# DLRM tower with a CIN on eight cores: first operands formed on chip, new order of blocks 0 to 3, x2 on GpSimd

### What does this kernel compute?

```python
e = jnp.stack([tbl_f[ids[:, f]] for f in range(39)], axis=1)      # (1024, 39, 16)
def _cin_layer(X0, Xi, W, b):
    Wr = W.reshape(H, F0_, Fi)
    return jnp.einsum('hjk,bjd,bkd->bhd', Wr, X0, Xi) + b[None, :, None]
X0 = Xi = e
for W, b in ((W0, b0), (W1, b1), (W2, b2)):                       # H = 128
    Xi = _cin_layer(X0, Xi, W, b)
    res.append(Xi.sum(axis=2))
z = jnp.concatenate(res, axis=1)                                  # (1024, 384)
h = jnp.concatenate([z, dense_ctx], axis=1)
h = jnp.maximum(h @ W_top1 + b_top1, 0.0)
h = jnp.maximum(h @ W_top2 + b_top2, 0.0)
return h @ W_top3
```

### Which lines change?

- Super-blocks 0 and 1: five gathers (one shared by both), each row spread over its block's columns by a mask on VectorE, then brought to rows by matmuls with banded 0/1 matrices; left and right operands are formed by matmuls with 0/1 matrices into PSUM. Their DRAM round trips are gone.
- Later super-blocks: table rows are gathered, stored and read back in contiguous runs (two stores; one read for the left operand, one or two for the right, one for the rows to transpose). ScalarE copies the left operand to PSUM, and VectorE's products read it there. W0's tiles are laid out to match, with 126 instead of 120 rows.
- w1's pieces are sent between the first gathers; the splits and casts are interleaved anew. Warm-up matmuls run on zeros instead of W0.
- VectorE takes six of the ten chunks and ScalarE four; VectorE's addition of two scaled chunks is gone; x2 is made on GpSimd but for the last two blocks. Four sets of scaled buffers instead of two, three of x2; g is formed three blocks later instead of two.
- GpSimd's gathers are placed between the folds; layer 0 of super-blocks 1 to 3 is placed otherwise among the chunks.

```diff
-LAG = 2
+LAG = 3
+MADE = 2
-K0 = R_TILE * FP
+WINDOWS = FP + 2
+K0 = R_TILE * WINDOWS
-ACT_CHUNKS = [1, 3, 5, 6, 8]
+ACT_CHUNKS = [1, 3, 6, 8]
+SCALED_BUFFERS = 4
+X2_BUFFERS = 3
-GATHERS = [-(-FP // f) for f in FIELDS]
-LATE_GATHERS = [8, 4, 2, 2, 3, 3, 2]
+GATHERS = [-(-FP * b // P) for b in SUPER_B]
+LATE_GATHERS = [8, 5, 4, 4, 3, 3, 3, 2]
+FIRST_LATE = [5, 3, 0, 0, 0]
+GATHERED_BEFORE_W1 = [(0, 1), (1, 2), (2, 3), (3, 4), (4, None)]
-WARM_UPS = 7
+WARM_UPS = 5
-MULTIPLY_AFTER = {1: [[5, 5, 6, 6, 7, 7, 7]], 2: [[4, 5, 6, 8], [2, 3, 5]], 3: [[5, 7], [2, 4, 6], [4, 6]]}
+MULTIPLY_AFTER = {1: [[5, 5, 6, 6, 7, 7, 7]], 2: [[9], [1, 2, 3, 4, 5, 6]], 3: [[7, 9], [2, 4, 6], [4, 6]]}
...
+        def product_of_made(s, t):
+            nc.vector.wait_ge(right_made, RIGHTS_MADE[s][t])
+            if t == 0:
+                nc.vector.wait_ge(left_kept, s + 1)
+            bank, at = right_made_at(s, t)
+            nc.vector.tensor_tensor(tiles_of(s, t, 1), bank[0:K0, at:at + P], x_left[s][:, 0:P],
+                                    ALU.mult).then_inc(prod_ready, 1)
+        def product(s, t):
...
-            engine.tensor_tensor(prod[s % 2][:, t, 0:n], x_left[s % 2][:, 0:n], prod[s % 2][:, t, 0:n],
-                                 ALU.mult).then_inc(pool_prod_ready if s in POOL_PRODUCTS else prod_ready, 1)
+            nc.vector.tensor_tensor(tiles_of(s, t, 1), left_bank[0:K0, 0:n], tiles_of(s, t, 1),
+                                    ALU.mult).then_inc(prod_ready, 1)
...
+            sp.wait_ge(bands_made, 3)
+            for i, g in GATHERED_BEFORE_W1:
+                if g is not None:
+                    sp.wait_ge(first_gathered[g], 16)
+                load_w1(i)
...
+            def make_x2(n):
+                chains = acc[n % ACC_BUFFERS]
+                pool.wait_ge(fold_step, FOLDS * (n + 1))
+                wait(pool, g_ready, n - X2_BUFFERS + 1)
+                pool.tensor_tensor(x2[n % X2_BUFFERS][:, :], chains[:, 0, :], chains[:, 1, :], ALU.add)\
+                    .then_inc(x2_ready, 1)
...
-            def add_scaled(n):
-                dve.wait_ge(scaled_ready, len(ACT_CHUNKS) * n + 2)
-                nc.vector.tensor_tensor(scaled[n % 2][0][:, :], scaled[n % 2][0][:, :], scaled[n % 2][1][:, :],
-                                        ALU.add).then_inc(add_done, 1)
...
+            def spread_row(g):
+                dve.wait_ge(first_gathered[g], 16)
+                nc.vector.tensor_tensor(spread_rows[:, g, :, :], emb_first[:, g:g + 1, :].broadcast_to([P, BLOCK_B, D]),
+                                        same_row[:, :, :].broadcast_to([P, BLOCK_B, D]), ALU.mult)\
+                    .then_inc(rows_spread, 1)
...
+            def make_rows(s, bank):
+                for i, (g, a) in enumerate(MADE_FROM[s]):
+                    pe.wait_ge(rows_spread, g + 1)
+                    last = nc.tensor.matmul(bank[0:FP, 0:P], bands[:, a, :],
+                                            spread_rows[:, g, :, :].rearrange("p b d -> p (b d)"),
+                                            start=(i == 0), stop=(i == len(MADE_FROM[s]) - 1))
+                last.then_inc(rows_made, 1)
+            def make_left(s, bank):
+                pe.wait_ge(rows_ready, s + 1)
+                nc.tensor.matmul(bank[0:K0, 0:P], thrice[:, :, :].rearrange("p j r -> p (j r)"), x0_rows[:, s, :],
+                                 start=True, stop=True).then_inc(left_made, 1)
+            def make_right(s, t):
+                bank, at = right_made_at(s, t)
...
+                nc.tensor.matmul(bank[0:K0, at:at + P], shifted[:, t, :, :].rearrange("p j r -> p (j r)"), x0_rows[:, s, :],
+                                 start=True, stop=True).then_inc(right_made, 1)
...
                 for c in range(CHUNKS):
                     layer1_chunk(n, c)
+                    if n == 0 and c == 0:
+                        for t in range(TILES):
+                            layer0_tile(1, t)
```

More of the change, by code:

```diff
@@ L120, in dlrm_cin_tower @@
     AX = mybir.AxisListType
-    cols_dram = [nc.dram_tensor(f"x0_columns{s}", (EXT * COLS[s] // D, D), f32)[:, :] for s in range(SUPERS)]
+    cols_dram = [nc.dram_tensor(f"x0_columns{s}", ((ROW_PARTS[s] + EXTRA_PARTS) * GATHERS[s], D), f32)[:, :] for s in range(SUPERS)]
     ctx = ExitStack()
@@ L155, in dlrm_cin_tower @@
         acc = [sb(f"acc{i}", [P, CHAINS, H]) for i in range(ACC_BUFFERS)]
-        scaled = [[sb(f"scaled{i}_{a}", [P, CHUNK_J * H]) for a in range(len(ACT_CHUNKS))] for i in range(2)]
+        scaled = [[sb(f"scaled{i}_{a}", [P, CHUNK_J * H]) for a in range(len(ACT_CHUNKS))]
+                  for i in range(SCALED_BUFFERS)]
         fold = sb("fold", [P, CHUNK_J * H])
-        x2 = [sb(f"x2_{i}", [P, H]) for i in range(2)]
+        x2 = [sb(f"x2_{i}", [P, H]) for i in range(X2_BUFFERS)]
         g_all = sb("g_all", [P, GC, B])
@@ L202, in dlrm_cin_tower, with tiles_of, right_made_at @@
         block = ctx.enter_context(nc.Block())
-        def product(engine, s, t):
-            if t == 0:
-                engine.wait_ge(x_loaded[s], X_LOADED)
+        def tiles_of(s, first, count):
+            return prod[s % 2][:, first * COLS[s]:(first + count) * COLS[s]]
+        def right_made_at(s, t):
+            if s == 0:
+                return ((t_bank[2], t_bank[3], t_bank[4])[t // 2] if t < TILES - 1 else left_bank), P * (t % 2)
+            return (t_bank[2], P * t) if t < 4 else (t_bank[3], P * (t - 4))
@@ L214, in wait_product @@
         def wait_product(engine, s, t):
-            before = [r for r in range(s) if (r in POOL_PRODUCTS) == (s in POOL_PRODUCTS)]
-            engine.wait_ge(pool_prod_ready if s in POOL_PRODUCTS else prod_ready, TILES * len(before) + t + 1)
-        X_LOADED = 16 * (1 + R_TILE)
+            engine.wait_ge(prod_ready, TILES * s + t + 1)
+        X_LOADED = 16
         DIAG_LOADED = 16 * BLOCK_B
         TOP_LOADED = 16 * 7
-        STORES = {}
+        COLS_STORED = 16 * 2
         @block.sync
@@ L242, in load_x @@
-            def load_x(s):
[L245 to L249, removed]
+                at = 0
+                for parts in (ROW_PARTS[s], EXTRA_PARTS):
+                    to = cols_dram[s][at:at + parts * GATHERS[s], :].rearrange("(p g) d -> p (g d)", g=GATHERS[s])
+                    sp.dma_start(to, emb[s][0:parts, :, :].rearrange("p g d -> p (g d)")).then_inc(cols_stored[s], 16)
+                    at += parts * GATHERS[s]
@@ L250, in load_x @@
+            def load_x(s):
+                sp.wait_ge(cols_stored[s], COLS_STORED)
+                sp.wait_ge(l0_done, TILES * (s - 1))
+                cols = cols_dram[s]
+                (_, _), (one, _) = cols.ap
+                rs, n = COLS[s] * one, COLS[s]
+                left = bass.AP(tensor=cols.tensor, offset=cols.offset, ap=[[rs, WINDOWS], [0, R_TILE], [one, n]])
+                sp.dma_start(x_left[s % 2][:, 0:n], left).then_inc(left_loaded[s], 16)
                 for t, count, loaded in ((0, FIRST_TILES[s], x_loaded[s]),
@@ L251, in load_x @@
                                          (FIRST_TILES[s], TILES - FIRST_TILES[s], x_rest_loaded[s])):
[L252 to L257, removed]
+                    if count:
+                        right = bass.AP(tensor=cols.tensor, offset=cols.offset + t * rs,
+                                        ap=[[rs, WINDOWS], [TILES * rs, R_TILE], [one, count * n]])
+                        sp.dma_start(tiles_of(s, t, count), right).then_inc(loaded, 16)
@@ L259, in load_diag @@
+                if s - 2 >= MADE:
+                    sp.wait_ge(xs_ready, s - 1)
+                rows = bass.AP(tensor=cols.tensor, offset=cols.offset, ap=[[rs, FP], [one, n]])
+                sp.dma_start(x_rows[s % 2][:, 0:n], rows).then_inc(x_rows_loaded[s], 16)
+            def load_diag(first, s):
                 sp.wait_ge(xs_stored, s + 1)
-                if s >= 2:
+                sp.wait_ge(diag_zeroed, 2)
+                buffer, at = diag_at(first)
+                if s > MADE:
@@ new lines, in _ @@
+            store_cols(4)
+            load_x(4)
+            load_diag(3, 3)
+            store_cols(5)
+            load_x(5)
+            load_diag(4, 4)
+            store_cols(6)
+            load_x(6)
+            load_diag(5, 5)
+            sp.dma_start(w2[:, :, :].rearrange("p j h -> p (j h)"), w2_t).then_inc(w2_loaded, 16)
+            sp.dma_start(top1[:, :, :], w_top1[0:3 * P, :].rearrange("(i p) n -> p i n", p=P)).then_inc(top_loaded, 16)
+            sp.dma_start(top_dense[:, :], w_top1[3 * P:3 * P + D, :]).then_inc(top_loaded, 16)
@@ L377, in _, with folds @@
                     pool.affine_select(**select).then_inc(diag_made, 1)
-            def folds(n):
+                gather(MADE, par)
+            pool.wait_ge(x1hi_ready, 1)
+            for i in range(2, GATHERS[MADE]):
+                gather(MADE, i)
+            def folds(n, gathers):
                 chains, half = acc[n % ACC_BUFFERS][:, :, :].rearrange("p c h -> p (c h)"), CHAINS * H
```

(144 more changed lines are left out.)

329 lines of the change are left out of this document (168 added, 161 removed).

### What did one profiled run look like?

One profiled execution on the slowest core, in us unless ns is written; L12 is line 12 of the kernel. 1 busy time (PEld: TensorE's weight loads), 2 busy tenths in 40 slices (PEclk: granted clock), 3 DMA queues, 4 the chain that ended last, 5 costly groups with the idle time before them and its releaser, 6 DMA issues.

```text
span 201.1 us, 2947 instructions; the slowest of 8 cores (195.5 to 201.1 us)
## 1 busy us (share of the span) xinstructions
PE 178.3 (89%) x774; PEld 133.5 (66%) x774; DVE 148.9 (74%) x388; ACT 114.7 (57%) x382; POOL 137.8 (68%) x142
## 2 busy tenths in 40 slices
PE   0097379999849999999997999999999999999995
PEld 0042367866637776767684768777777778877994
DVE  3214239699499899999989999799989698985000
ACT  2112038773635587648687557686766878884013
POOL 4777708887798889898989888572855658664000
PEclk9999757999999999999999999999999999999999
DMA  4684951623712650024994015961000000000000
GB/s 71 167 167 125 270 138 18 189 27 59 208 46 20 152 163 12 2 22 107 259 297 165 3 18 159 235 167 21 0 0 0 8 5 7 0 2 0 3 0 0
DMA packets 22376, 16.64 MB, mean 83 GB/s; under 512 B 12950, under 2 KB 20951, under 8 KB 22231
## 3 DMA queue, kind: packets, MB, share of 16 engines
q1 hardware_dynamic: 20983, 16.12, 31.5%
q0 software_dynamic: 1376, 0.33, 2.8%
HBM read 15.63 MB, written 0.49 MB: 80 GB/s over the span
## 4 chain that ended last, share of the span: by engine, by line
PE 54%; DMA 18%; DVE 16%; SPq 5%; issue 4%; POOL 3%; ACT 1%; DVEq 0%
PE t_bank L687 34%; PE x_bank L666 8%; DVE prod L211 6%; DMA x_columns<-emb 6%; DMA emb<-table,idx 6%; DVE acc L563 6%; DMA prod<-x_columns 5%; PE g_bank L767 4%; PE g_bank L704 3%; POOL prod L211 2%; DVE x L575 2%; PE t_bank L752 2%; SPq L255 1%; SPq L230 1%; SPq L249 1%
## 5 line engine op out<-in xcount | busy, mean ns | idle before, releaser
L455 ACT ACTIVATE scaled<-t_bank,x_scale 128x128 f32<-128x128 f32 x320 | 90.3, 373 | 38.6 <-PE t_bank L687 36.3
L687 PE MATMUL t_bank<-w_hi,x_hi 128*128 128x512 f32 (+1 forms) x160 | 75.7, 473 | 2.2 <-ACT x_hi L441 1.3
L563 DVE SCALAR_TENSOR_TENSOR acc<-t_bank,x_scale,acc 128x128 f32<-128x128 f32 x256 | 72.0, 338 | 6.1 <-PE t_bank L687 5.5
L687 PE MATMUL t_bank<-w_lo,x_hi 128*128 128x512 f32 (+1 forms) x160 | 63.0, 394 | 0.0
L687 PE MATMUL t_bank<-w_hi,x_lo 128*128 128x512 f32 (+1 forms) x160 | 62.9, 393 | 0.0
L359 POOL DMA_INDIRECT emb<-table,idx x43 | 44.0, 1024 | 12.0 <-issue 10.8
L390 POOL TENSOR_TENSOR fold<-fold,scaled 128x512 f32<-128x512 f32 x30 | 40.1, 1335 | 5.7 <-ACT scaled L455 1.7
L211 DVE TENSOR_TENSOR prod<-x_left,prod 120x384 f32<-120x384 f32 (+2 forms) x42 | 35.4, 868 | 6.8 <-DMA prod<-x_columns 4.5
L687 PEld LDWEIGHTS t_bank<-w_hi,x_hi 128*128 128x128 f32 x160 | 30.6, 191 | 12.5 <-DVE acc L563 1.7
L687 PEld LDWEIGHTS t_bank<-w_lo,x_hi 128*128 128x128 f32 x160 | 30.8, 192 | 8.9
L666 PE MATMUL x_bank<-prod,w_sum 120*128 120x384 f32 (+2 forms) x98 | 33.0, 443 | 4.0 <-DVE prod L211 3.6
(11 more groups left out here) (53 smaller groups left out, 104.6 us busy)
## 6 DMA issues: line engine op xcount, KB each, us to landing
prod<-x_columns SPq DMA_DIRECT2D x12, 240.0 KB
w<-w_t SPq DMA_DIRECT2D x1, 2496.0 KB
prod<-x_columns SPq DMA_DIRECT2D x12, 180.0 KB
g_all<-w_t SPq DMA_DIRECT2D x3, 512.0 KB
prod<-x_columns SPq DMA_DIRECT2D x6, 140.0 KB
prod<-x_columns SPq DMA_DIRECT2D x3, 280.0 KB
top<-w_top SPq DMA_DIRECT2D x1, 768.0 KB, 9.1
x_left<-x_columns SPq DMA_DIRECT2D x4, 180.0 KB
```

Source lines behind the costliest of these rows:

```text
L455: last = nc.scalar.activation(scaled[n % 2][a][:, i * H:(i + 1) * H], t_bank[(CHUNKS * n + c) % T_BANKS][:, i * H:(i + 1) * H], ACT.Copy, ...
L563: nc.vector.scalar_tensor_tensor(total, t_bank[(CHUNKS * n + c) % T_BANKS][:, x * H:(x + 1) * H], x_scale[:, n, j:j + 1], total if e >= CH ...
L687: last = nc.tensor.matmul(bank[:, 0:w], x[s % 2][:, cols], wt[:, fields], start=(i == 0), stop=(i == 2))
```

### What were the times without the change?

| | |
|---|---|
| runs (us) | 203.73, 203.98, 212.6; median 203.98 |
| profiled execution | span 201.1 us (cores 195.5 to 201.1) |
| TensorE busy | 178.3 us (89%) |
| VectorE busy | 148.9 us (74%) |
| ScalarE busy | 114.7 us (57%) |
| GpSimd busy | 137.8 us (68%) |
| GpSimd folds, mean of one | 1335 ns (and 1297) full, 887 halving, 755 into the chains |
| chain of waits by engine | PE 54%, DMA 18%, DVE 16%, issue 4%, POOL 3% |

### What was predicted before the run?

It took the transfers before layer 1, then from block 4 the chain over VectorE, as the bound: 204 - 10 (start) - 7 (later blocks) + 1 (GpSimd) = 188 us, up to 1 less for full clock: 187, range 180 to 194.

### Faster or slower?

Faster: a run takes 6.9% less time than it did.

The kernel after takes 189.78 us (median of 4 runs, 188.85 to 190.82) against 203.86 us before: ratio 0.931, 95% interval 0.927 to 0.935, 14.1 us less. The cores now span 184.3 to 187.1 us instead of 195.5 to 201.1. In some executions of any of these kernels one die ran several us longer at a lower clock, and the ratios and intervals leave those out.

What follows compares the result with a forecast made beforehand.

Steps and rivals of the forecast that it cites:

- Start of layer 1: TensorE's first layer-1 matmul, before at 28.23 us, would start near 17 us once small matmuls replace the DRAM round trip.
- the third gather: Last of the three gathers needed for the first operands, taken to land near 12 us.
- Block 0: First block: the earlier layer 1, less 1 us given back for slow feeding, would gain 10 us.
- This slow feeding: In block 0, w1 is sent only after the first gathers and must be cast: 1 us given back.
- Blocks 0 to 3: Blocks before block 4: the gain from the early start would hold at about 10 us.
- late gathers against the old stalls: Super-blocks 2 and 3, still through DRAM: 2 us given back for late gathers, against about 2 us of stalls before.
- From block 4 on: Later blocks: relieving VectorE would gain 2.5 us in each of three three-block periods, 7.5 in all, 6 to 8 expected.
- TensorE's own part: TensorE's work in three blocks from block 4 on: 20.4 us plus seven layer-0 tiles, together 26.8 of 29.3 us.
- Handing x2 over: Moving x2, made in 1.88 us with the wait included, off VectorE: one of three reliefs behind the 7.5 us.
- GpSimd, forecast to cost 1 us: GpSimd at 9 to 12 us a block against TensorE's 9, mostly absorbed by deeper buffers: 1 us lost.
- The forecast of 205 us if it set the pace: Strongest way to no gain: GpSimd at 12 us in blocks 0 to 7 returns about 20 us; slower given 0.02.
- Full clock in block 0: TensorE running at full clock in block 0 would give up to 1 us more.

Runs made afterwards that it cites:

- the early start alone: The kernel before, with operands of super-blocks 0 and 1 read at once from rows of the table itself, without gathers or DRAM round trip: 199.95 us.

### Why the kernel is faster, and where the prediction held

**The outcome.** 203.9 to 189.8 us, forecast 187 (180 to 194): in the range, 2.8 us too low. Two parts carry it in the new kernel. The first operands are formed on chip, so that layer 1 starts at 19.1 instead of 28.2 us (slowest cores) and block 0's results are scaled 7.1 us earlier on the median core; a start made 8.8 us later cost the new kernel 8.3 us. And VectorE reads one operand of the layer-0 products from PSUM; with it read from SBUF again the new kernel took 196.1 us, 6.3 more. The old order of blocks 2 and 3 made it 1.9 us slower, little more than the noise. Taking the start in proportion, these come to an estimated 15 us (6.7 + 6.3 + 1.9) against 14.1 measured. On the median core they come to about 14 at the start of block 15, where 11.7 was gained, so they overlap or another part costs something; that remainder wasn't taken apart. The other 2 us or so of the 14.1 are there because the cores lie closer together than before; why they do wasn't tried.

**What the parts gave in the old kernel.** There the early start alone gave 4.2 us, the PSUM reading alone 2.3, both together 1.9, and the PSUM reading with the new order nothing that can be measured. GpSimd's products stood behind 17 gathers (TensorE waited 4.1 us for them), ScalarE or VectorE stood before super-block 3's operands (5.75 us with the PSUM copy), and forming g waited 4.4 us for small loads in SyncE's row. Much of what was won before came back at the next of these. The change also moves gathers between the folds, merges the transfers and forms g three blocks later; the slowest core of after shows no wait of TensorE over 0.7 us after block 0. Which of these three clears the way wasn't tried alone. The two runs with the early start in the old kernel are also muddied: on two or three of their cores ScalarE waited 6.5 to 10.1 us at its first x1 for an event that the profile doesn't name. By the median core at the start of block 15 the early start gave 4.6 us, both together 5.0, and the PSUM reading alone cost 0.8.

**Start of layer 1, forecast at 17 us.** It was 19.1 on the slowest core and 19.9 on the median one. That it came near is partly luck. The forecast let the third gather land near 12 us, as the first had taken 6.06 us before; all three had landed before 8.5 us. The steps from there to x1 took 6.0 us, where 5 were forecast, so x1 was ready at 14.5. What it left out was program order: TensorE forms super-block 1's rows and operands first, and these waited for a gather landing at 15.2 us and took 3.9 us more; on four other cores they waited for a piece of w1 instead.

**Block 0, forecast at 10 us gained.** It was 7.4 us on the slowest core and 7.1 on the median one: 9.1 us from the start of layer 1 (8.0 on the median core), less 1.7 (about 1), as ScalarE casts w1's pieces before the first scaling. This slow feeding was forecast, at 1 us.

**Blocks 0 to 3, forecast at 10 us gained by block 4.** Measured 10.8 on the slowest core and 10.6 on the median one, but for the wrong reasons: 7 at block 0, then 3 to 4 more by block 4, where the forecast had set late gathers against the old stalls and expected nothing. It had not looked at the products there. Before, two products of 384 columns took 3.94 us together while GpSimd folded; with the products from SBUF the new kernel is 5.5 us behind at block 4, and with the old order 2.7.

**From block 4 on, forecast at 7.5 us.** This step failed in its size: three periods at 2.5 us. TensorE's own part was right (26.8 forecast, 27.1 measured), but only one period of the old kernel was looked at, 29.3 us long. By the starts of blocks 4, 7, 10 and 13 the old periods were 28.4, 29.2 and 27.3 us, and the gain 3.6 us on the slowest core, about 1.5 on the median one. The one period was its worst, and the last, with no gathers left, was nearly as short as after. That the total is nevertheless near the forecast is luck: too much was expected at block 0 and from block 4 on, too little between.

**Handing x2 over.** The forecast named it first among VectorE's reliefs, from a row in which x2 took 1.88 us. The same chain held two products that took 3.80 us together:

```profile
105.13 3.80 DVE prod L211 x2
...
114.23 1.88 DVE x L575
```

Handing x2 over showed no gain: with x2 back on VectorE (and the products from SBUF in both) the time was 196.16 against 196.12 us. With only the PSUM reading put into the old kernel, x2 stayed on VectorE and the periods still were 27 us. The relief is the PSUM operand: products of 384 columns take 0.55 instead of 0.79 to 1.05 us on average. Three products of 256 columns took 3.99 us from SBUF beside 2.56 us of GpSimd folds, and 1.08 us from PSUM. The Trainium skill, page SBUF — State Buffer, section "SBUF: two separate sides", says that a VectorE instruction with two SBUF inputs and a GpSimd one that reads SBUF take an exclusive lock on a shared pair of ports, so that the later one waits for the whole of the other; the trace agrees, with 2.9 us more for 2.56 us of folds. By the Trainium skill, the same page's section "Who interferes with whom", a VectorE instruction with at most one SBUF input, outside the two-port modes, doesn't contend, and this too agrees: the PSUM form showed 0.41 to 0.56 us for all 35 products on every core. That PSUM is just the faster memory is ruled out: a product of two SBUF operands with no fold beside it took 0.54 us.

**GpSimd, forecast to cost 1 us.** It cost nothing visible: its folds waited 9.0 us for ScalarE, and a fold took 1.295 us, much as before. From block 1 to 7 it was busy 52.0 of 57.5 us, 8.7 us a block, where 9 to 12 were forecast. The forecast of 205 us if it set the pace did not come about.

**Full clock in block 0, forecast to give up to 1 us.** No gain shows on the slowest core. The granted clock was 0.50, the lower level of 1.2 GHz, from 28 to 32 us before and from 19 to 21 us after, where layer 1 starts, and after it fell to 0.50 again from 29 to 31 us, once TensorE had waited 2.1 us.

### What carries over to other kernels?

Before costing a VectorE operation, look at its shortest time beside its mean: a tensor_tensor of two SBUF operands that took 0.54 us by itself and up to 2.2 us next to GpSimd's folds had its shortest time throughout once one operand lay in PSUM, at the price of a ScalarE copy of about 0.5 us for each seven products. An early start is worth its full length only where nothing later waits for work that doesn't move with it; look for gathers and small loads that stand in program order before a later stage. And read a periodic gain over every period and several cores, not over the one that the chain happens to show.

### What did the runs show of the hardware?

Gathers of the same size took very different times to land: the three issued at 3.4, 4.8 and 6.1 us had all landed by 8.5 us, the third within 2.4 us, while the fifth, issued at 8.63 us as w1's load began, took 6.6 us. The median core hides the slowest: before, cores ended between 195.5 and 201.1 us with the same work, and block 3 began anywhere from 58.6 to 65.2 us; after, from 49.1 to 52.5 us, and the cores end within 2.8 us of each other.
